# Joint first layer: reads on GpSimd in half chunks, small VectorE operands in a PSUM bank, consumers moved later, idle matmuls of another size

**Profiler page.** The page is one execution under the profiler, slowest core; times in us unless marked ns, Lnnn a source line. Parts: engine busy times, 40 slices in busy tenths (PEclk is TensorE's granted clock), DMA queues, the critical chain, the costliest instruction groups (busy, mean ns, idle before and its releaser), DMA issues. The chain is left out here.

```text
span 857.7 us, 14455 instructions
## 1 busy us (share of the span) xinstructions
PE 590.7 (69%) x4978; PEld 316.6 (37%) x4978; DVE 624.6 (73%) x2069; ACT 407.9 (48%) x861; POOL 188.0 (22%) x235
## 2 busy tenths in 40 slices
PE   2798311227867866778734579995999995899363
PEld 1355211113433433455511335664533331355211
DVE  6688599889789889756378557786558885554787
ACT  3524234335434434412335256663768884477254
POOL 6800000220220220220000020001059994102000
PEclk9999855557667768669765578998889997799756
DMA  3000950000000000000000000001000000000001
GB/s 73 0 1 0 309 135 3 13 0 14 13 6 8 13 8 5 14 12 1 1 1 0 1 2 3 5 4 51 0 2 1 1 1 0 1 2 2 1 0 49
DMA packets 36684, 16.21 MB, mean 19 GB/s; under 512 B 21571, under 2 KB 34435, under 8 KB 36227
## 3 DMA queue, kind: packets, MB, share of 16 engines
q1 hardware_dynamic: 36610, 15.29, 7.1%
HBM read 10.05 MB, written 5.24 MB: 18 GB/s over the span
## 5 line engine op out<-in xcount | busy, mean ns | idle before, releaser
L541 PE MATMUL ps<-bandmask,identb 128*128 128x512 bf16 x400 | 136.7, 445 | 9.3 <-DVE r_minus_A L1017 9.3
L835 ACT ACTIVATE r_decayed<-r_hist,gb 128x64 f32<-128x64 f32 x256 | 74.9, 340 | 113.0 <-DVE r_hist L999 112.1
L739 PE MATMUL ps<-ctrl_W,WT 128*128 128x16 f32 x254 | 57.6, 304 | 39.8 <-DVE ctrl_W L1008 39.2
L739 PEld LDWEIGHTS ps<-ctrl_W,WT 128*128 128x128 f32 x254 | 49.8, 238 | 89.9 <-DVE ctrl_W L1008 87.4
L541 PEld LDWEIGHTS ps<-bandmask,identb 128*128 128x128 bf16 x400 | 44.0, 139 | 48.9 <-issue 40.4
L1986 DVE TENSOR_REDUCE tops<-ps 128x8 f32<-128x1024 f32 x32 | 39.2, 1225 | 18.7 <-PE ps L1872 18.7
L869 ACT ACTIVATE ctrl_W<-ps 128x16 f32<-128x16 f32 x128 | 23.3, 182 | 54.3 <-PE ps L739 51.4
L1965 POOL TENSOR_TENSOR t_halves<-t_e 128x512 f32<-128x512 f32 x32 | 40.4, 1264 | 33.5 <-ACT t_e L1936 33.3
L985 DVE TENSOR_TENSOR r_prod<-r_hist,r_kbt 128x72 f32<-128x72 f32 x256 | 47.4, 226 | 0.1
L699 POOL TENSOR_SCALAR r_ms<-r_ms 128x32 f32<-128x32 f32 x8 | 2.1, 257 | 201.2 <-DVE r_ms L1037 201.2
L999 DVE TENSOR_TENSOR r_hist<-r_decayed,r_outer 128x64 f32<-128x64 f32 x256 | 45.6, 218 | 0.3 <-DVE r_hist L999 0.2
(11 more groups left out here) (416 smaller groups left out, 1403.9 us busy)
## 6 DMA issues: line engine op xcount, KB each, us to landing
qkv_dram<-f_qkv SPq DMA_DIRECT2D x3, 1024.0 KB, 6.5
heads_k<-qkv_dram SPq DMA_DIRECT2D x1, 1024.0 KB, 9.0
heads_v<-qkv_dram SPq DMA_DIRECT2D x1, 1024.0 KB, 9.4
heads_q<-qkv_dram SPq DMA_DIRECT2D x1, 1024.0 KB, 5.8
o_dram<-heads_q SPq DMA_DIRECT2D x8, 128.0 KB, 1.7
r_oT<-o_dram SPq DMA_DIRECT2D x8, 128.0 KB, 2.9
out_dram<-x_res SPq DMA_DIRECT2D x4, 256.0 KB, 2.6
xnT<-in_L_ffn_w_dram SPq DMA_DIRECT2D x2, 256.0 KB, 3.5
```

Of the source, the lines that this page charges most:

```text
L541: nc.tensor.matmul(out, K.identb[:, :], K.bandmask[:, :, :].rearrange("p a k -> p (a k)"), start=True, stop=True, skip_group_check=True)
L739: nc.tensor.matmul(step_cols(n), K.wt["L0_xattn_A"], gs[:, n % 2, :], start=False, stop=True, skip_group_check=True).then_inc(s["fed"], 1)
L835: nc.scalar.activation(decayed[:, h, :, :], hist[:, t, h, :, 0:HD], ACT.Copy, scale=gam[:, h, t:t + 1]).then_inc(s["decayed"], 1)
```

**Timings so far.**

| | before |
|---|---|
| median of 3 runs | 859.55 us (858.13 to 860.08) |
| profiled execution: time / span | 859.64 us / 857.7 us |
| VectorE busy, whole span | 624.6 us (73%) |
| TensorE matmul busy | 590.7 us (69%) |
| GpSimd busy | 188.0 us (22%) |
| first product of the delta steps, from first to last | 117.7 us to 364.3 us |
| VectorE busy in the 30 us from 280 us | 25.81 us |
| GpSimd busy in the same 30 us | 6.36 us |
| granted TensorE clock, 256 to 258 / 264 to 266 / 272 to 274 us | 0.50 / 1.00 / 0.50 |
| last product of the second recurrence | 421.0 us |

**Computes.**

```python
def step(state, inp):                       # gated delta rule
    q_t, k_t, v_t, g_t, b_t = inp
    state = state * jnp.exp(g_t)[..., None, None]
    v_err = (v_t - jnp.einsum('bhkv,bhk->bhv', state, k_t)) * b_t[..., None]
    state = state + jnp.einsum('bhk,bhv->bhkv', k_t, v_err)
    o_t = jnp.einsum('bhkv,bhk->bhv', state, q_t) * scale
    return (state, o_t)
...
normed_reads = _rmsnorm(reads, mnorm_scale).reshape(b, s, d)
fused = jnp.concatenate([normed_reads, normed_p20], axis=-1)
return jax.nn.sigmoid(gate_in) * (fused @ out_W + out_b)
...
def step(carry, xs):                        # cross-attention recurrence
    r = decay * r + kt * vt
    retained = (qt * r).reshape(B, D)
    inp = retained @ Wi.T + bi
    gate = jax.nn.sigmoid(inp @ Wg.T + bg)
    blended = gate * state + (1.0 - gate) * inp
    state = jnp.tanh(blended @ A.T + inp @ Bm.T)
```

**Patch.**

- `weigh` and `read` of chunks 0 to 6 go from VectorE to GpSimd, in half chunks of 8 steps, the sum as three pairwise additions; chunk 7 stays on VectorE.
- `err`, `outer` and a copy of 16 steps of `kbt` (`kb_near`, one copy per chunk) lie in PSUM bank 7.
- The square of the reads moves from 2 to 6 steps behind the chunk, its sum from 3 to 7, the product with the inverse root from 5 to 12. All later consumers move by one step, the gate's consumer by two (25 to 27), `LEAD` from 28 to 29.
- An idle matmul has 256 columns in place of 512 and writes the second half of bank 0 or 1; there are six per step (four from t = S on) in place of two.
- A few banks of the transposes ahead of the loop change.

```diff
-def keep_busy(nc, K, out, n):
+def keep_busy(nc, K, out, n, start=True):
 
 
     for _ in range(n):
-        nc.tensor.matmul(out, K.identb[:, :], K.bandmask[:, :, :].rearrange("p a k -> p (a k)"), start=True, stop=True,
+        nc.tensor.matmul(out, K.identb[:, :], K.bandmask[:, 0:out.shape[-1] // S, :].rearrange("p a k -> p (a k)"), start=start, stop=True,
                          skip_group_check=True)
 
...
-    LEAD = 28
+    LEAD = 29
     FIRST = CH + LEAD
+    X_BANKS = (4, 5, 6, 3)
+    SQUARED = 6
+    HALF = CH // 2
     WINDOW = S + CH + LEAD
-    LAST_T = S + 47
-    FILL_FROM = CH + 14
+    LAST_T = S + 48
+    FILL_FROM = CH + 15
     with ExitStack() as tmp:
         def sb(name, shape, dt=FP):
...
-        err = sb("r_err", [P, 2, HD])
-        outer, decayed = sb("r_outer", [P, 2, HD, HD]), sb("r_decayed", [P, 2, HD, HD])
+        decayed = sb("r_decayed", [P, 2, HD, HD])
+        outer = K.bank[7][:, 0:2 * HD * HD].rearrange("p (h a c) -> p h a c", h=2, c=HD)
+        err = K.bank[7][:, 128:128 + 2 * HD].rearrange("p (h c) -> p h c", h=2)
+        kb_near = K.bank[7][:, 144:144 + CH * 2 * W].rearrange("p (t h w) -> p t h w", h=2, w=W)
...
+                pool.wait_ge(s["q_scaled"], 1)
+
+                def read(i):
+
+                    steps, ahead = slice(i * HALF + 1, (i + 1) * HALF + 1), 6 * i
+                    pool.wait_ge(s["step"], 8 * ((i + 1) * HALF + 1))
+                    for h in range(2):
+                        hv = hist[:, steps, h, :, 0:HD]
+                        g.tensor_tensor(out=hv, in0=hv, in1=q_of(h, i * HALF, HALF), op=ALU.mult).then_inc(s["folded"], 1)
+                    for w in (HD // 2, HD // 4):
+                        for h in range(2):
+                            pool.wait_ge(s["folded"], ahead + (1 if w == HD // 2 else 3) + h)
+                            g.tensor_tensor(out=hist[:, steps, h, :, 0:w], in0=hist[:, steps, h, :, 0:w],
+                                            in1=hist[:, steps, h, :, w:2 * w], op=ALU.add).then_inc(s["folded"], 1)
+                    for h in range(2):
+                        pool.wait_ge(s["folded"], ahead + 5 + h)
+                        g.tensor_tensor(out=vv[:, h, :, i * HALF:(i + 1) * HALF].rearrange("p c t -> p t c"),
+                                        in0=hist[:, steps, h, :, 0], in1=hist[:, steps, h, :, 1],
+                                        op=ALU.add).then_inc(s["reads"], 1)
                 for c in range(NCH + 1):
                     if c < NCH:
-
+                        for i in range(2 * c, 2 * c + 2) if c < NCH - 1 else ():
+                            read(i)
                         pool.wait_ge(s["read_sums"], c + 1)
                         g.tensor_scalar(ms[:, :, :], ms[:, :, :], 1.0 / HD, 1e-6, ALU.mult, ALU.add).then_inc(s["mean_sq"], 1)
                         pool.wait_ge(s["mean_sq"], c + 1)
...
                     if t < WINDOW - CH // 2:
-                        keep_busy(nc, K, K.bank[7][:, :], 2)
-                    c = chunk_at(t, 16)
+
+                        if t == FILL_FROM:
+                            keep_busy(nc, K, half_bank(0, 1), 1)
+                            keep_busy(nc, K, half_bank(1, 1), 1)
+                        keep_busy(nc, K, half_bank((n // CH + 1) % 2, 1), 6 if t < S else 4, start=False)
+                    c = chunk_at(t, 17)
...
-                    c = chunk_at(t, 2)
+                    c = chunk_at(t, SQUARED)
                     if c >= 0:
-                        act.wait_ge(s["reads"], 2 * (c + 1))
+                        act.wait_ge(s["reads"], 4 * (c + 1) if c < NCH - 1 else 4 * c + 2)
                         if c:
                             act.wait_ge(s["read_sums"], c)
                         nc.scalar.activation(osq[:, :, :, :], vv[:, :, :, c * CH:(c + 1) * CH], ACT.Square).then_inc(s["read_sq"], 1)
-                    c = chunk_at(t, 20)
...
                     for h in range(2 if t < S else 0):
                         if t:
                             dve.wait_ge(s["step"], (t - 1) * 8 + 7 + h)
+                        if t % CH == 0 and h == 0:
+                            V.tensor_copy(kb_near[:, :, :, :], kbt[:, t:t + CH, :, :]).then_inc(s["k_near"], 1)
+                        if t % CH == 0:
+                            dve.wait_ge(s["k_near"], t // CH + 1)
                         V.tensor_tensor(out=prod[:, h, :, :], in0=hist[:, t, h, :, :],
-                                        in1=kbt[:, t, h, :].unsqueeze(1).to_broadcast([P, HD, W]),
+                                        in1=kb_near[:, t % CH, h, :].unsqueeze(1).to_broadcast([P, HD, W]),
                                         op=ALU.mult).then_inc(s["step"], 1)
                     for h in range(2 if t < S else 0):
...
-                    c = chunk_at(t, 0)
-                    if c >= 0:
-                        dve.wait_ge(s["q_scaled"], 1)
-                        dve.wait_ge(s["step"], 8 * min(t + 1, S))
-                        weigh(c)
-                    c = chunk_at(t, 1)
-                    if c >= 0:
-                        read(c)
-                    c = chunk_at(t, 3)
+                    if t == S:
+                        dve.wait_ge(s["step"], 8 * S)
+                        weigh(NCH - 1)
+                    if t == S + 1:
+                        read(NCH - 1)
+                    c = chunk_at(t, SQUARED + 1)
                     if c >= 0:
                         dve.wait_ge(s["read_sq"], c + 1)
                         if c:
                             dve.wait_ge(s["o_inverse"], c)
                         V.tensor_reduce(ms[:, :, :], osq[:, :, :, :].rearrange("p h c t -> p h t c"), AX.X,
                                         ALU.add).then_inc(s["read_sums"], 1)
-                    c = chunk_at(t, 5)
+                    c = chunk_at(t, SQUARED + 6)
                     if c >= 0:
                         dve.wait_ge(s["o_inverse"], c + 1)
                         V.tensor_tensor(out=o[:, c, :, :, :], in0=vv[:, :, :, c * CH:(c + 1) * CH], in1=heads(inverse[:, :, :]),
                                         op=ALU.mult).then_inc(s["o_ready"], 1)
-                    c = chunk_at(t, 18)
+                    c = chunk_at(t, 19)
                     if c >= 0:
 
                         dve.wait_ge(s["proj"], c + 1)...
-                    c = chunk_at(t, 22)
+                    c = chunk_at(t, 23)
                     if c >= 0:
 
                         dve.wait_ge(s["retained"], NC)
...
-                    c = chunk_at(t, 25)
+                    c = chunk_at(t, 27)
                     if c >= 0:
                         dve.wait_ge(s["gate"], c + 1)
```

More of the change, by code:

```diff
@@ L547, in recurrences @@
     names = ("k_sq", "k_fold", "k_squares", "k_std", "k_inverse", "k_scaled", "q_sq", "q_fold", "q_squares", "q_std",
-             "q_inverse", "q_scaled", "out_W", "w_loaded", "wt_done", "wt_evac", "later", "k_bias", "decayed", "step", "weighed",
+             "q_inverse", "q_scaled", "out_W", "w_loaded", "wt_done", "wt_evac", "later", "k_bias", "decayed", "step", "weighed", "k_near", "folded",
              "reads", "read_sq", "read_sums", "mean_sq", "o_inverse", "o_ready", "stored", "loaded", "x_turned", "xT", "ctx_loaded",
@@ L715, in _ @@
                     for j in range(BC):
-                        last = nc.tensor.transpose(K.bank[4 + c][:, j * S:(j + 1) * S], K.x[:, c * BC + j, :], K.ident[:, :])
+                        last = nc.tensor.transpose(K.bank[X_BANKS[c]][:, j * S:(j + 1) * S], K.x[:, c * BC + j, :], K.ident[:, :])
                     last.then_inc(s["x_turned"], 1)
                 pe.wait_ge(s["w_loaded"], 16 * (len(WN) + 2))
-                for i in range(len(WN)):
+                for i in range(len(WN) - 1):
                     nc.tensor.transpose(K.bank[i // 4][:, (i % 4) * D:(i % 4 + 1) * D], wraw[:, i, :], K.ident[:, :])
                 pe.wait_ge(s["xT"], 1)
+                nc.tensor.transpose(K.bank[4][:, 128:128 + D], wraw[:, len(WN) - 1, :], K.ident[:, :])
                 nc.tensor.transpose(K.bank[4][0:3, 0:64], s1[:, :], K.ident[0:64, 0:64])
@@ L728, in _ @@
                     for j in range(BC):
-                        last = nc.tensor.transpose(K.bank[4 + c][:, j * S:(j + 1) * S], K.xn[:, c * BC + j, :], K.ident[:, :])
+                        last = nc.tensor.transpose(K.bank[c][:, j * S:(j + 1) * S], K.xn[:, c * BC + j, :], K.ident[:, :])
                     last.then_inc(s["ctx_turned"], 1)
@@ L750, in _ @@
                                          start=True, stop=False, skip_group_check=True)
-                    c = chunk_at(t, 17)
+                    c = chunk_at(t, 18)
                     if c >= 0:
@@ L763, in _ @@
                                          skip_group_check=True).then_inc(s["centered"], 1)
-                    c = chunk_at(t, 20)
+                    c = chunk_at(t, 21)
                     if c >= 0:
@@ L772, in _ @@
                         last.then_inc(s["var_mm"], 1)
```

(16 more changed lines are left out.)

**Forecast.** VectorE's delta recurrence was taken to set the pace, about 1.19 us a step. Terms -34 - 27.5 - 6.5 + 50 + 3.6 + 1 = -13 us, with +9 for TensorE, gave -4 to -6: 854 us, range 838 to 874.

**Effect.** The edit cost 1.2% of the run time.

| | before | after |
|---|---|---|
| median | 859.06 us (858.13 to 860.08, 4 runs) | 869.41 us (866.87 to 871.52, 4 runs) |
| ratio after/before | | 1.0117, 95% interval 1.0091 to 1.0142 |
| profiled execution: time / span | 859.64 / 857.7 us | 866.87 / 864.9 us |
| VectorE busy, whole span | 624.6 us | 603.4 us |
| GpSimd busy | 188.0 us | 260.7 us |

What follows compares the result with a forecast made beforehand.

Steps and rivals of the forecast that it cites:

- The waits at `fed_in`: Joint layer: VectorE waits through GpSimd's long and short powers before the normalised input; seven such waits add 50 us.
- The waits that end: VectorE's 27.5 us of waits at the product with the inverse root end, and 6.5 of 8.5 us for the gate.
- What leaves VectorE counts in full: Joint layer: two products and two reductions leave VectorE in seven of eight chunks, saving the full 34 us.
- GpSimd's reads fit beside it: Joint layer: GpSimd can do the moved reads alongside VectorE's delta recurrence, which sets the pace; no cost entered.
- PSUM operands at no change within 4 us: Operands placed in PSUM were left at no change in time, within 4 us.
- Nine us for TensorE bound at 1.2 GHz by 1,536 idle columns: After long waits TensorE restarts at 1.2 GHz; six idle matmuls take some 1.4 us, overrunning the step: +9 us.
- 3.6 us of copies and 1 us for one more lead step: Eight copies of 288 elements at about 0.45 us each add 3.6 us; one more lead step adds about 1 us.
- The way to slower: GpSimd's half-chunk reads over 7 us delay the square, TensorE stays at 1.2 GHz: near 876 us; slower overall 0.33.

**Why the prediction had the wrong sign.**

The main cause of the measured slowdown: the sum of the squares was moved into the step in which `fed_in` of the chunk before is wanted, and GpSimd, in program order, took the new chunk's long power (5.44 us) ahead of the short one (0.69 us) that `fed_in` waits for. VectorE idled 52.4 us there (1.5 us before). With only the two powers swapped the kernel took 822.23 us against 869.41; with only the later square put into the kernel before, that kernel went from 857.27 to 886.06 us. The forecast had this cost, at 50 us, and still came out faster, because it had too little for what else VectorE would pay.

- **The waits at `fed_in`, forecast as 50 us:** right in mechanism and size, 52.4 us.
- **The waits that end, forecast as 27.5 us for the long power and 6.5 of 8.5 us for the gate:** both waits went, 36.0 us. But part of the gate's wait only moved to the decays, see below.
- **"What leaves VectorE counts in full", 34 us:** the work did leave, 32.9 us in the rows. But its worth was about 29 us: with the reads back on VectorE the changed kernel took 898.55 us. What the forecast left out is contention: the gated product, the only operation of each step that still reads two SBUF tensors, went from 170 to 219 ns in the mean, 1189 ns at most, +6.2 us in all, and back to 171 ns with the reads on VectorE. "GpSimd's reads fit beside it" was true of GpSimd's time and not of the operands.
- **PSUM operands at no change within 4 us:** right against the kernel before (sum, product, outer product and addition at 219, 226, 219 and 218 ns before, 226, 221, 224 and 215 ns after). What was not seen is that the reads on GpSimd would have cost more than they saved without them: with the operands in SBUF the kernel took 919.18 us.
- **Nine us for TensorE bound at 1.2 GHz by 1,536 idle columns:** wrong. With 1,024 columns the kernel took 867.49 us, within the spread of 869.41 (866.87 to 871.52). Six idle matmuls did take 1.44 us at that level, as forecast; but the kernel was no faster with four.
- **The rest, forecast as 3.6 us of copies and 1 us for one more lead step:** the eight copies cost 3.6 us. Not in the sum were a wait for the projection (7.6 us in place of 0.9), one for the decays (6.3 in place of 0.3) and more waiting for the tanh before the gated product (23.6 in place of 17.2), 19.1 us together; what the one more lead step costs is among these.
- **The way to slower, half-chunk reads of over 7 us that leave TensorE at 1.2 GHz for most of a chunk:** it did not happen. The reads took 5.3 us a half chunk (74.6 us for 14). The 876 us given for it do not follow from its own terms either: 854 and 24 us are 878.

Put together from the rows, in us: -32.9 reads, -27.5 and -8.5 waits gone, +50.9 at `fed_in`, +3.6 copies. These are -14.4 us, and the forecast had -14.4 us for the same five. The rest of the rows is +6.2 for stretched gated products, +6.7 projection, +6.0 decays, +6.4 tanh: 25.3 us, where the forecast had 10 (9 for TensorE, 1 for the lead step). The failed step is thus this last part of the sum, the 9 and 1 us: everything else that would make VectorE slower was put down to TensorE's clock, which cost nothing that the runs can tell, while the waits that the moved consumers uncovered and the contention for SBUF stood at nothing.

All of it is +10.9 us. In the profiled executions the stretch that the rows cover grew by 12.3 us, the whole span by 7.2 and the medians by 10.3; that the sum lies so near the last figure is in part chance. Outside that stretch the seven traced kernels took between 550.2 and 556.4 us, the changed one 550.2 and the one before 555.3.

The wait for the decays can be read in the trace of the changed kernel:

```profile
225.97 0.47 ACT L929 ACTIVATE r_gate<-ps,cols 128x256 f32<-128x256 f32 x1 [1.95 <-PE ps L820]
226.34 0.57 ACT L865 ACTIVATE r_decayed<-r_hist,gb 128x64 f32<-128x64 f32 x2
226.78 0.46 DVE L1033 TENSOR_TENSOR r_hist<-r_decayed,ps 128x64 f32<-128x64 f32 x2 [1.45 <-ACT r_decayed L865]
```

ScalarE stands on TensorE for the gate and takes the next decays only behind it. Before, VectorE waited for the gate itself in the same step (8.5 us in eight waits) and never for the decays. Now the gate's consumer comes two steps later, and VectorE runs into the decays instead: six of its seven waits for ScalarE's decays stand behind the gate, 3.9 us, and one behind the variance of the layer norm, 0.7 us. So, as far as these rows show, 3.9 of the gate's 8.5 us came back under another name. The kernels with four idle matmuls, with the powers swapped and with the reads back on VectorE show the same order; where only the square was moved and the gate's consumer was left, all five such waits stand behind the variance and none behind the gate. No run moved the gate's consumer alone.

Of the projection's wait this much is seen. In the kernel before it was consumed two steps into a chunk, right behind the step in which VectorE spent 2.4 us on the reductions of the next reads; one step later, nothing hides it. It stayed at 0.9 us where only the square was moved, and at 6.9 to 10.3 us with fewer idle columns and with the reads back on VectorE, always with the consumers a step later. That it is the lost cover is argued from these rows; no run moved the consumers alone.

Of the tanh's 6.4 us, 3.6 lie behind the last delta step, where the longer lead adds a step. It waited 17.7 us with only the square moved, and 22.1 to 24.1 us with fewer idle columns, with the reads back on VectorE and with the powers swapped, so none of these three is the cause. What the cause is stays open.

**What to carry to other kernels.**

When an operation on an in-order engine is moved, look at what else that engine serves in the new place: the costly thing was not the power's 5.44 us, which existed before, but a 0.69 us operation queued behind it that everybody waited for. A wait that a move ends may have covered another: ask what each engine does next once it is gone (here 3.9 of 8.5 us came back one operation later). Price a move to a second engine in two parts, the time it frees and the operations on the first that share operands with it; here one small two-input operation gave back 6 of 34 us, and with the delta steps' operands in SBUF too, the kernel was slower (919.18 us) than with the reads left on VectorE (898.55 us). And when a wait is shown as "issue" with a round length, look in the timeline at which engine ends just before it.

**What the runs showed of the hardware.**

- GpSimd's elementwise operations on SBUF held up VectorE operations with two SBUF inputs, as in the timeline of the changed kernel with its two powers swapped:

```profile
293.58 2.61 POOL L708 TENSOR_TENSOR r_hist<-r_hist,r_qt 128x512 f32<-128x512 f32 x2
293.86 0.95 DVE L1043 TENSOR_TENSOR ctrl_W<-ctrl_W,r_gate 128x16 f32<-128x16 f32 x1
```

  A product of 16 elements per partition took 0.95 us beside it, 0.17 us alone. With one of the two inputs in PSUM the delta step's operations kept their times (215 to 226 ns); with both in SBUF the product, the outer product and the addition went to 280, 291 and 264 ns in the mean. GpSimd's long power showed this at its start alone: before the change, in all seven chunks with delta steps beside it, the pair of outer products that began with it took 0.41 or 0.44 us, and the next pair, still beside it, 0.34 or 0.35 us. The Trainium skill, "GPSIMD Engine Reference", section "Key points", says that GpSimd shares its SBUF interfaces with VectorE, with contention for instructions with two SBUF inputs; for the reads the trace agrees (291 against 224 ns for the outer product).
- Reading or writing a small operand in PSUM cost VectorE nothing measurable: 215 to 226 ns for operations of 64 and 72 elements with a PSUM operand, 218 to 226 ns without. The Trainium skill, "VectorE: DVE Perf Modes", section "The TRN2 errata", has a table with a fixed part of 120 cycles for a PSUM source against 58 for SBUF; for these operations the measurement shows no such gap, and it decides.
- More idle matmuls went with a higher TensorE clock and no gain in time: six of 256 columns a step in place of four, in the changed kernel, and the granted clock from 195 to 365 us was 0.83 against 0.77 of full speed, at 869.41 and 867.49 us.
